# Softplus as one activation, full rows for the step product, and the state's fade on GpSimd, in a two-layer convolution and scan kernel

**Profiler page.** How to read it: one execution, slowest core, us unless ns; L and a number is a source line. 1 busy time by engine, 2 the same in 40 slices (tenths; PEclk the granted TensorE clock), 3 DMA queues, 4 the chain that set the end, 5 groups by cost and what they waited for, 6 DMA issues and landing times. The chain is left out here.

```text
span 20499.9 us, 212654 instructions
## 1 busy us (share of the span) xinstructions
PE 15511.2 (76%) x65784; PEld 6498.5 (32%) x65784; DVE 16397.2 (80%) x12920; ACT 8793.6 (43%) x15005; POOL 9592.1 (47%) x4652
## 2 busy tenths in 40 slices
PE   7886789587885879857797677967789587885654
PEld 4423432134322343223432333313333144321201
DVE  3437989789787896878968799779987789787996
ACT  2254335543354433644336343454334543345332
POOL 1114645456354563445634455345544455444663
PEclk9978888588976889668896788968889588885555
DMA  2226666666556665576644766456664676556775
GB/s 77 79 76 162 174 170 167 166 180 174 146 148 170 174 174 141 146 184 164 183 133 143 186 170 180 133 147 185 168 172 126 161 191 166 155 140 167 184 184 135
DMA packets 1510407, 3218.98 MB, mean 157 GB/s; under 512 B 238140, under 2 KB 669224, under 8 KB 1507752
## 3 DMA queue, kind: packets, MB, share of 16 engines
q1 hardware_dynamic: 1509288, 3205.18, 58.5%
HBM read 2473.41 MB, written 731.12 MB: 156 GB/s over the span
## 5 line engine op out<-in xcount | busy, mean ns | idle before, releaser
L1853 POOL TENSOR_TENSOR HC<-H,BR 128x1024 f32<-128x1024 f32 x3072 | 7421.0, 2417 | 7260.8 <-DVE H L1721 4003.3
L1721 DVE TENSOR_TENSOR_SCAN H<-dA,CR,PU 128x1024 f32<-128x1024 f32 x2304 | 5396.3, 2342 | 203.6 <-ACT CR L1082 38.2
L751 PE MATMUL PU<-PT,SELB 96*128 96x512 bf16 x6144 | 2309.2, 465 | 2981.3 <-DVE H L1721 2552.0
L1082 ACT ACTIVATE dA<-dA,A 128x1024 f32<-128x1024 f32 x3072 | 3504.6, 1143 | 2009.3 <-DMA dA<-dld 1976.8
L1462 DVE TENSOR_TENSOR PU<-PU,BR 128x1024 f32<-128x1024 f32 x3072 | 3728.4, 1214 | 699.0 <-PE PU L751 669.2
L751 PE MATMUL PB<-RA,RB 128*128 128x64 f32 (+4 forms) x11424 | 3967.9, 497 | 118.2 <-DVE RB L1462 53.3
L751 PEld LDWEIGHTS PB<-RA,RB 128*128 128x128 f32 (+3 forms) x11424 | 1821.2, 192 | 1990.2 <-issue 1768.5
L751 PE MATMUL PY<-HC,CB 128*32 128x256 f32 x24576 | 2412.4, 472 | 30.3 <-POOL HC L1853 24.7
L1721 DVE TENSOR_TENSOR_SCAN H<-dA,PU 128x1024 f32<-128x1024 f32 x768 | 1755.1, 2285 | 319.7 <-ACT CR L1082 208.7
L751 PEld LDWEIGHTS PU<-PT,SELB 96*128 96x128 bf16 x6144 | 497.6, 104 | 4625.0 <-issue 4146.5
L751 PE MATMUL PB<-RA 128*128 128x384 f32 (+2 forms) x4272 | 1799.0, 561 | 56.1 <-ACT RA L1082 45.3
(11 more groups left out here) (167 smaller groups left out, 17902.3 us busy)
## 6 DMA issues: line engine op xcount, KB each, us to landing
dA<-dld SPq DMA_DIRECT2D x3072, 512.0 KB, 5.5
PT<-ptd SPq DMA_DIRECT2D x2304, 64.0 KB, 4.2
BR<-bcd SPq DMA_DIRECT2D x256, 512.0 KB, 7.5
ptd<-RA SPq DMA_DIRECT2D x176, 576.0 KB, 4.0
y0d<-RA SPq DMA_DIRECT2D x512, 192.0 KB, 4.9
RA<-y0d SPq DMA_DIRECT2D x128, 768.0 KB, 6.5
yd<-YS SPq DMA_DIRECT2D x768, 128.0 KB, 4.7
tkd<-RB SPq DMA_DIRECT2D x256, 262.0 KB, 4.9
```

The costliest lines, as they stand in the source:

```text
L751: return nc.tensor.matmul(out, w, x, start=start, stop=stop, skip_group_check=True)
L1082: return ac.activation(out, in_, f, **kw)
L1721: v.tensor_tensor_scan(h, a, x, 0.0 if first else K.CR[:, gi:gi + 1], MUL, ADD).then_inc(S["s_scan"], 1)
L1853: po.tensor_tensor(K.HC[:, w % NHC, :], K.H[:, w % NH, :], K.BR[:, (w // 24) % NBR, 1, :], MUL).then_inc(S["s_mulC"], 1)
```

**Starting point.**

- median of 3 runs: 20519.97 us (20516.81 to 20520.26)
- the profiled execution: 20501.79 us, its span 20499.9 us
- DVE busy over the span: 16397.2 us (80%)
- PE busy over the span: 15511.2 us (76%)
- POOL, ACT busy: 9592.1 us (47%), 8793.6 us (43%)
- mean granted PE clock: 0.79

**Reference program.**

```python
dt = jax.nn.softplus(dt + dt_bias)
da = jnp.exp(dt * A)
h = da_t[..., None, None] * h + dtx_t[..., None] * B_t[:, :, None, :]
y_t = jnp.einsum('bhpn,bhn->bhp', h, C_t)
```

```python
delta = jax.nn.softplus(jnp.einsum('bkrl,kdr->bkdl', dts, dt_proj_w) + dt_proj_b[None, :, :, None])
h = jnp.exp(d_t[..., None] * A) * h + (d_t * u_t)[..., None] * b_t[:, :, None, :]
fused = jnp.swapaxes(fused.reshape(B, H, W, 2, C // 2), 3, 4).reshape(B, H, W, C)
```

**Modification.** What it does:

1. Softplus is one activation on ACT. In f, `f.steps` writes the product plus bias (Identity) to `R0`, and a new step `f.soft`, after every second p, runs Softplus over four units in place. Abs, Relu, Exp, Ln and DVE's addition are gone; `E0` holds only the product, with four buffers, `R0` has ten. In `b.setup` one Softplus replaces three activations and DVE's max-and-add, and its three parts are now eight.
2. `f.steps` multiplies full rows: `dtw` lies in a zeroed tile of 128 rows, 800 columns, loaded at `f.begin`, after a memset on POOL (`f_wd`); the product is 128x128 by 128x512 in place of 6x96 by 6x512. `XD` has four buffers in place of eight.
3. The fade of `b.out` runs on POOL into a buffer of its own (`HF`); DVE adds `pst` to it.
4. `h.final`: five matmuls of 96 columns; the first clears the bank and writes the even columns, the next two accumulate into the odd ones. `PERM` is gone.
5. The tables `TAKEN` of the first and middle rounds are new, and the middle rounds are written out, without the loop on the chip.

```diff
-NR = 6
+NR, NE, NX = 10, 4, 4
+NDL = 5
...
-        "b.setup": [18 * W_CHAIN, 8 * W_CHAIN, 12 * W_CHAIN],
+        "b.setup": [4 * W_CHAIN] * 8,
...
-        "f.steps": [0.9 * W_F] * 4 + [0.5 * W_F] * 2,
-        "f.split": [0.5 * W_F] + [1.0 * W_F] * 2 + [0.5 * W_F] * 2 + [None],
+        "f.steps": [0.9 * W_F] * 4, "f.soft": [1.0 * W_F] if i % 2 else [],
+        "f.split": [1.0 * W_F] * 2 + [0.5 * W_F] * 2,
...
-        yield from self.woven(16, None, "f.project", "f.steps", "f.split")
+        yield from self.woven(16, None, "f.project", "f.steps", "f.soft", None, "f.split")
...
-        mm(pb[0:96, :], K.dtw[32 * h:32 * h + 6, kk, m * 96:(m + 1) * 96], K.XD[t_][32 * h:32 * h + 6, :],
-           True, True).then_inc(S["f_dt"], 1)
+        c = h * 384 + kk * 192 + m * 96
+        mm(pb[:, :], K.dtw[:, c:c + 128], K.XD[n % NX], True, True).then_inc(S["f_dt"], 1)
...
-            mm(o, K.XT[:, i % 2, 0, s_], K.WP[:, 0:192], True, False)
-            mm(o, K.XT[:, i % 2, 1, s_], K.WP[:, 192:384], False, False)
-            mm(o, K.LB[i % 2][:, s_], K.PERM[:, 0:192], False, False)
-            mm(o, K.XB[i % 2][:, s_], K.PERM[:, 384:576], False, False)
-            t = mm(o, K.XB[i % 2][:, s1], K.PERM[:, 576:768], False, True)
+
+            mm(o[:, 0::2], K.LB[i % 2][:, s_], K.IDENT[0:96, 0:96], True, False)
+            mm(o[:, 1::2], K.XT[:, i % 2, 0, s_], K.WP[:, 0:96], False, False)
+            mm(o[:, 1::2], K.XT[:, i % 2, 1, s_], K.WP[:, 96:192], False, False)
+            mm(o[:, 0:96], K.XB[i % 2][:, s_], K.IDENT[0:96, 0:96], False, False)
+            t = mm(o[:, 96:192], K.XB[i % 2][:, s1], K.IDENT[0:96, 0:96], False, True)
...
     def f_begin(_, p):
         take_over(ac, R, "e")
-        ac.preload_act_table_set("natural_log_exp_and_others")
...
-            act(K.E0[u % NR][:, o], pb[0:96, :], ACT.Abs, bias=bias).then_inc(S["f_st"], 1)
-            act(K.R0[u % NR][:, o], pb[0:96, :], ACT.Relu, bias=bias).then_inc(S["f_st"], 1)
...
+        act(K.R0[u % NR][:, strip(i)], R.bank(("f.steps", p, part))[0:96, :], ACT.Identity,
+            bias=K.vec("dtb1", (kk + 2 * h) * 2 + m)).then_inc(S["f_st"], 1)
+
+    def f_soft(p, _):
+
+        ac.wait_ge(S["f_st"], 4 * p + 4)
+        for u in range(2 * p - 2, 2 * p + 2):
+            act(K.R0[u % NR], K.R0[u % NR], ACT.Softplus).then_inc(S["f_sp"], 1)
...
-            tt(hv.rearrange("p (h q) -> p h q", h=6), hv.rearrange("p (h q) -> p h q", h=6),
-               K.AT[0:32, u * 6:u * 6 + 6].unsqueeze(2).to_broadcast([32, 6, 64]), MUL).then_inc(S["b_fade"], 1)
...
-            tt(hv, hv, pst[0:32, 0:384], ADD).then_inc(S["b_state"], 1)
+            v.wait_ge(S["b_fade"], u + 1)
+            tt(hv, K.HF[k], pst[0:32, 0:384], ADD).then_inc(S["b_state"], 1)
...
-            tt(r, r, e, ADD).then_inc(S["f_sum"], 1)
...
+    def b_out(u, p):
+        if p:
+            return
+        k = u % 2
+        if u == 0:
+            po.wait_ge(S["b_act"], 2)
+        if u < 2:
+            po.wait_ge(S["h0"], 16)
+        else:
+            po.wait_ge(S["b_state"], u - 1)
+        po.tensor_tensor(K.HF[k].rearrange("p (h q) -> p h q", h=6),
+                         K.HS[0:32, k * 384:(k + 1) * 384].rearrange("p (h q) -> p h q", h=6),
+                         K.AT[0:32, u * 6:u * 6 + 6].unsqueeze(2).to_broadcast([32, 6, 64]), MUL).then_inc(S["b_fade"], 1)
...
+        po.memset(K.dtw, 0.0).then_inc(S["f_wd"], 1)
...
-        if NB > 2:
-            with nc.Fori(1, NB - 2, 2) as i:
-                for o in range(2):
-                    q = (1 + o) % 2
-                    run_round(K, scan=(i + o, q), fin=(i + (o - 1), 1 - q), pre=(i + (o + 1), 1 - q))
+        for i in range(1, NB - 1):
+            run_round(K, scan=(i, i % 2), fin=(i - 1, 1 - i % 2), pre=(i + 1, 1 - i % 2))
```

More of the change, by code:

```diff
@@ new lines @@
+    ("middle", "POOL"): counts(
+        "00000000000000000090000000000000000000000000000000000000000000000000000000000000000000000000000000000000000000"
+        "0000000000000000000000000ZS00000000000000000000000000000000000000000000000000000000000000000Zo00a00000o00000a0"
+        "0000o00000a00000000000e00k00000000o00a00000o00000a00000o00a00000000000000000000000m00000000000000000000o000007"
+        "00000700000700000700000700000700000700000700000700000700000700000700000700000700000700000700000700000700000700"
@@ L379, in emptied @@
         return [("a_tk", 2 * c + 1), ("a_tk", 2 * c + 2)]
-    if name == "b.setup" and p == 1:
-        return [("b_dve", 9), ("b_act", 4)]
-    if name == "b.setup" and p == 2:
-        return [("b_dve", 14)]
+    if name == "b.setup" and p == 4:
+        return [("b_dve", 8), ("b_act", 2)]
+    if name == "b.setup" and p == 6:
+        return [("b_dve", 13)]
     if name == "b.prepare":
@@ L619, in __init__ @@
         self.YO = [ra(384) for _ in range(4)]
+        self.HF = [rb(384, 32) for _ in range(2)]
         ra, rb = both()
@@ L1138, in b_setup @@
     def b_setup(_, p):
-        if p == 0:
+        if p == 1:
             take_over(ac, R, "a")
-            act(K.S1, K.PRK, ACT.Abs).then_inc(S["b_act"], 1)
-            ac.wait_ge(S["b_act"], 1)
-            act(K.S1, K.S1, ACT.Exp, scale=-1.0).then_inc(S["b_act"], 1)
-            ac.wait_ge(S["b_act"], 2)
-            act(K.S1, K.S1, ACT.Ln, bias=K.ONE[:, 0:1]).then_inc(S["b_act"], 1)
-        if p == 1:
-            p2 = R.bank(("b.setup", 0, 1), 1)
-            ac.wait_ge(S["b_dve"], 10)
+            act(K.S0, K.PRK, ACT.Softplus).then_inc(S["b_act"], 1)
+        if p == 5:
+            p2 = R.bank(("b.setup", 0, 4), 1)
+            ac.wait_ge(S["b_pe"], 1)
             act(K.AT, p2[:, 0:384], ACT.Exp).then_inc(S["b_act"], 1)
+        if p == 6:
+            ac.wait_ge(S["b_dve"], 9)
             act(K.S2, K.S2, ACT.Exp).then_inc(S["b_act"], 1)
@@ L1283, in f_project @@
         ac.wait_ge(S["f_xp"], n + 1)
[L1284 to L1287 removed]
+        if n >= NX:
+            ac.wait_ge(S[f"xd{n % NX}"], 16 * (n // NX))
+            ac.wait_ge(S["f_dt"], 8 * ((n - NX) // 2) + 8)
+        act(K.XD[n % NX], R.bank(("f.project", p, part))[:, :], ACT.Copy).then_inc(S["f_xd"], 1)
     def f_steps(p, part):
@@ L1291, in f_steps @@
         m = v % 2
-        if part == 0 and p >= NR // 2:
-            ac.wait_ge(S["f_x2"], 2 * p + 2 - NR)
-            for u in (2 * p, 2 * p + 1):
-                ac.wait_ge(S[f"dl{u % NR}"], 16 * (u // NR))
-        if part < 4:
-            i, h = divmod(part, 2)
-            u, o = 2 * p + h, strip(i)
-            pb = R.bank(("f.steps", p, part))
-            bias = K.vec("dtb1", (kk + 2 * h) * 2 + m)
-            ac.wait_ge(S["f_dt"], 4 * p + part + 1)
-            act(K.E0[u % NR][:, o], pb[0:96, :], ACT.Abs, bias=bias).then_inc(S["f_st"], 1)
-            act(K.R0[u % NR][:, o], pb[0:96, :], ACT.Relu, bias=bias).then_inc(S["f_st"], 1)
-        else:
-            u = 2 * p + part - 4
-            ac.wait_ge(S["f_st"], 2 * (4 * p + 2 + part - 4) + 1)
-            act(K.E0[u % NR], K.E0[u % NR], ACT.Exp, scale=-1.0).then_inc(S["f_exp"], 1)
@@ L1309, in f_split @@
-    def f_split(p, part):
-        if part == 0:
-            for u in (2 * p, 2 * p + 1):
-                ac.wait_ge(S["f_exp"], u + 1)
-                act(K.E0[u % NR], K.E0[u % NR], ACT.Ln, bias=K.ONE[0:96, 0:1]).then_inc(S["f_ln"], 1)
-        elif part < 3:
-            u = 2 * p + part - 1
-            ac.wait_ge(S["f_sum"], 2 * u + 2)
+        i, h = divmod(part, 2)
+        u = 2 * p + h
+        if i == 0 and u >= NR:
+            ac.wait_ge(S["f_sum"], u - NR + 1)
+            ac.wait_ge(S[f"dl{u % NDL}"], 16 * (u // NDL))
@@ L1806, in b_prepare @@
         if u == 0:
-            po.wait_ge(S["b_dve"], 12)
+            po.wait_ge(S["b_dve"], 11)
         if u >= 3:
@@ L1877, in sync_setup @@
     sp.dma_start(K.WP[:, :], A["wop"]).then_inc(S["weights"], 16)
-    for i in range(2):
-        sp.dma_start(K.WD[32 * i:32 * i + 6, :].rearrange("r (k c) -> r k c", k=2),
-                     A["dtw"][:, 2 * i:2 * i + 2, :]).then_inc(S["weights"], 16)
     sp.wait_ge(S["xin0"], 16)
     sp.wait_ge(S["xin1"], 16)
-    sp.wait_ge(S["weights"], 48)
+    sp.wait_ge(S["weights"], 16)
 def sync_round(K, R):
@@ L2212, in _consts @@
     put("one3", one3)
-    perm = np.zeros((96, 768), np.float32)
-    for j in range(96):
-        perm[j, 2 * j] = 1
-        perm[j, 192 + 2 * j + 1] = 1
-        perm[j, 384 + j] = 1
-        perm[j, 576 + 96 + j] = 1
-    put("perm", perm)
     return c
```

417 lines of the change are left out of this document (206 added, 211 removed), and 2 rows, old and new, of the table SHARED.

**Estimate beforehand.** DVE was taken to bound b, PE a and d, ACT the end of f. Six middle rounds (-744), round 1 (-124), round 0 (-47) and round 9 (-8) gave -923: about 19600 us, range 19380 to 19950.

**After the run.** Run time went down by 3.9%.

The changed kernel takes 19723.28 us (median of 4 runs, 19713.39 to 19734.0), the kernel before 20520.11 us beside it (4 runs, 20516.81 to 20527.92). The ratio is 0.9611, with a 95% interval of 0.9595 to 0.9628: 797 us less, or 3.9%. The forecast was 19600, with a range of 19380 to 19950. Direction and range held; the gain was 797 us where 923 were summed, and that the two lie so near each other is in part luck: round 0 gave 44 us more than forecast, the other rounds some 190 less. How the two sums differ inside is the better part of what follows.

A forecast was written before the change was run, and what follows sets the result against it.

The forecast's parts named there:

- DVE sets the pace, with no gap left: Stage b: DVE busy 591 of 600 us, so time taken from DVE there was worth its full length.
- rival 3: PE takes over in b, a, d and e: 59 us lost in each of seven rounds, 20010 us; chance 0.13.
- 64 x 0.951 = 61: Stage b: 64 fades a round at 951 ns leave DVE, worth -61 us.
- rival 4: Stage b: the fade comes late on POOL and DVE waits 2.6 us per unit, 20760 us; chance 0.03.
- the fade was no bound there: Round 0's b: moving the fade was given only -10 us, with bounds 0 and -61.
- full rows at half clock take no less than six rows: Stage f: reason for taking PE's pace as 11.5 us per pair, though padded to full rows.
- rival 1: Stage f: full rows lift PE's clock, pairs take 10 to 10.3 us, 140 us less, 19460 us; chance 0.24.
- 10.0 us if they exclude each other: Stage f, per pair: DVE's 5.7 us and POOL's 4.3 us run one after the other.
- PE at half clock over 0.92: Stage f: PE sets the pace at 11.5 us per pair; bounds 9.6 and 14.7.
- The moved slots: Scan slots shifted between a middle round's stages: a -17, c +4, d +17, e +18, b +4, others -7; sum +19 us.
- 64 units in some 620 us: Sign for stage b: its length after the change, with DVE still above 95% busy and not waiting for POOL.
- d near 195 us: Sign for stage d: its length after the change, with DVE above 90% busy.

The follow-up runs named there:

- run 125: Not a follow-up run: the words say that both kernels execute 125 scan instructions between the first and last `b.mix`; no time or ratio belongs to it.
- the experiment: The changed kernel with the fade put back on DVE, ahead of the YO product: 19979.34 us, ratio 0.9743 to the kernel before.
- the run with four more than that: The changed kernel with Softplus called for two units after each pair instead of four after every other pair: 19753.91 us, ratio 0.9635.
- the one order tried: The changed kernel with each b.out p 0 and b.mix one slot earlier on PE in b: 19690.58 us, ratio 0.9600.

**Why the prediction was right, and where it was not.**

**b, the fade.** Forecast -61, with one slot more -57; measured -39 on the mean of six rounds. Two things failed. The first is the step "DVE sets the pace, with no gap left", carried over to the kernel after: DVE's idle time in b rose from 17 to 30 us, 6 of the 13 by waits for PE's products, 3 by a wait for ACT's `CR`, and 3 by gaps of 0.09 us ahead of scan instructions. That is rival 3's mechanism, at under a quarter of the 59 us a round it was given. The second is the term's size, 64 x 0.951 = 61. Over the whole of b DVE's busy time fell from 625 to 574 us, 52: the fades between the first and the last `b.mix` take 58 us by their records, on the mean of the six rounds, and part of that overlaps their neighbours' records. The slot more is not there either: between these two marks both kernels run 125 scan instructions. So -52 and +13 give the -39. The fade on POOL takes 818 ns, between the bounds of 0.73 and 1.47, and nobody waits for it: rival 4 did not occur. One reading of the earlier trace rows was too simple. 951 ns is no property of a 32x384 operation on two SBUF operands; it is a mean of 0.52 and 1.87 us. The price of the operation on DVE depended on where POOL stood, and the new order alone, with the fade on DVE, has 8 blocked fades of 60 where it had 19.

**Round 0's b.** Forecast -10 with bounds of 0 and -61; measured -42, and all of it is the fade, as the experiment gives it back. "the fade was no bound there" is the step that failed, though DVE was half idle (87 of 150 us in the middle of that stage): the fade stood ahead of the `YO` product that empties PE's bank, so its 0.89 us lay on the cycle from PE over DVE back to PE. 42 us over 64 units are 0.66 us each. PE's granted clock in 400:550 rose with it, from 0.92 to 0.99, and is 0.92 again with the fade on DVE; what of the 0.66 us is the shorter cycle itself and what the clock was not separated.

**f.** Forecast 242 us, measured 249 to 251, and by another road. The reason given, "full rows at half clock take no less than six rows", put PE at 11.5 us per pair. In fact the clock rose to 0.75 and above, as rival 1 has it, and a record fell from 1095 to some 740 ns. The Trainium skill (TensorE: Matmul & The Clock Gate, What's actually happening) was used to speak against that, since the clock there follows how busy PE has been; here it was 0.50 at 76% busy with six rows and 0.75 at 63% with full rows, so the measurement decides against that use of it. But f did not fall to rival 1's length: 17 us a round came from the clock, and the pair still took 11.4 us. What set it was neither PE (70 of 100 us) nor ACT (75). DVE's differences wait for POOL's (1.90 us, 1.22 without), and one chain of copies, differences and stores runs through both; the buffers were 0.6 us of the pair, order another part. The nearest term of the forecast is its "10.0 us if they exclude each other", worked out and then set below PE's 11.5. Had the clock not risen, f would have been 266 us.

By its terms f came out like this, in middle rounds: 48 to 50 us from the end of e to DVE's first product where 39 + 4 stood, 182 to 185 from the first to the last product where 35 + 150 stood, 16 behind it where 14 stood. So the pairs agree to 3 us, and for the wrong reason: the step that failed is "PE at half clock over 0.92", too dear by the clock and without the wait between DVE and POOL. Two errors stood against each other in the term that looked best; that is luck. No run puts the old softplus back, so what ACT's shorter work gave of the 65 us is the rest of a sum, not a measurement.

**The moved slots.** a, g, h and d came as forecast within 3 us. c gave +12 for +4 and e +5 for +18. Together they are some +9 where +15 stood (b's +4 aside); by stage the price of a slot was read right where the stage was saturated before (a, d) and guessed elsewhere. No run moves the slots by themselves.

**`b.setup`, `h.final`, the loop.** `b.setup`: forecast -8, measured -3 to -4. Round 9, where -8 stood for the cheaper matmuls, did not get shorter. The loop is 0, now shown by a run of its own. The two table loads more of a middle round's f were to be hidden in full; in the run with four more than that, 2.5 of their 5.1 us were.

**Softplus** takes 1.05 us as assumed, and ACT no longer bounds f.

A middle round's total is -98 on the mean for -124: 18 are missing in b, 9 in f and 5 in `b.setup`, and the moved slots gave 6 back. In round 1, -94 for -124, b gave -36 for -54, a with the setup +19 for +5, e -10 for -21, f -64 for -65, and c with d -3 for +11. In round 0, -91 for -47, b gave 32 more than forecast, f 6 less, and 12 of a with the setup and 6 of c stood in no term.

**The signs that were to show it.** "64 units in some 620 us" does not fit the forecast's own -57, which gives 585; 604 were measured. "d near 195 us" does not fit its +17 either, which gives 214; 213 to 219 were measured.

What remains open: why PE and ACT's `CR` come later in b, with its clock there at 0.87; the one order tried took 4 us of DVE's idle time away. Why the chain of f at six rows costs 17 us when PE has room was read off the lengths of its operations, and not tested by itself.
